# Edge stage of a graph kernel: the source one-hot split into a static weight tile and a short moving tile written at a table's PSUM offset

## Chip, cores and metric

One core of one Trainium2 chip. The metric is device time in microseconds of that core for one execution, lower is better. The program is one launch; the host only lays the inputs out.

## The reference

A graph network over 3125 nodes with 256 features and 50000 edges runs four layers: a three-step GCN, an attention layer, a GIN layer with an MLP, and a two-step GAT. The layers all need two things made from the edges, and the change lies where these are made:

```python
np.random.seed(seed)
src = randint(0, 3125, (50000,))
dst = minimum((3125 * uniform(50000) ** 2.0).astype(int32), 99999)
order = argsort(dst, stable=True)          # edges sorted by destination
src, dst = src[order], dst[order]
edge_attr_64 = normal((50000, 64))

# counts of edges between nodes: the GCN, attention and GIN sums are products with this matrix
A[src, dst] += 1
# edge embedding of the GIN layer, summed over the edges of each destination
e = relu(edge_attr_64 @ ee_w1 + ee_b1)
E = segment_sum(e, dst, 3125)
```

A is not formed in the reference; there the same sums are written as gathers by src and segment sums by dst. The kernel forms it, 3125 x 3125 in 16 bits, and a mask of where it is zero, in DRAM.

## The kernel before

The work is 25 blocks of 125 destination nodes (P = 125, NB = 25). The 50000 edges are 400 tiles of 125 edges, taken two at a time as 200 pairs; since the edges are sorted by destination, a block meets a short window of pairs, and a pair on the border of two blocks is worked in both (223 visits). Two stages are touched.

`stage_windows` (L66) finds for each block the first and the last pair that meets it. VectorE takes the smallest and largest destination of each pair (L128, L129), TensorE spreads them over partitions (L159), VectorE compares and reduces (L137 to L152), and SP writes the table to DRAM and reads it back as one row, `k.windows` (L95, L97). GpSimd fills `k.src_iota`, for 25 chunks of 125 source nodes the number of the node, padded to 128 (L103, L105).

`stage_edges` (L164) loops over blocks and, inside, over the pairs of the window (`Fori(lo, hi)`, bounds in registers that each engine loads from `k.windows`, L213). The engines run in parallel and meet at semaphores; `t` counts pairs over the whole stage. For a pair:

- SP (L256) loads the edge features of the pair, 128 x 250, two slots.
- ScalarE makes `r_hi`, the 16-bit part of relu of the edge MLP (L385), and the 16-bit parts of the next pair's features, `f_hilo` and `f_low` (L376, L377).
- VectorE makes, for each of the two tiles, `dst_hot` (L334, 125 edges x 125 destinations of the block) and `src_hot` (L335, 125 edges x 25 chunks x 128 sources), each by comparing a row of numbers with the edge's number. Then the low part `r_lo` (L338), a copy `sum_hot` of both dst_hot (L341), and the low features of the next pair (L316).
- TensorE multiplies, for each tile, the 25 chunks of src_hot as weights with dst_hot as the moving operand, into 25 areas of 125 columns in seven PSUM banks (L445): fifty matmuls a pair, all at fixed addresses. Then sum_hot with r_hi and r_lo into `esum` (L451, L453), four matmuls, and the edge MLP of the next pair, four matmuls (L425, L427).

Everything that a pair writes for TensorE has one buffer per tile of the pair; the next pair's hots wait for `s_used`.

At the end of a block VectorE makes the mask of the block before (L324) and ScalarE and VectorE move PSUM into `a_out` (L394, L351 to L355). GpSimd stores a_out, the edge sums and the mask (L275, L276, L281). TensorE clears seven banks with a zero matmul each (L438) and goes on.

SP's queue at the start of the stage (L237 to L256) has, in this order: src and dst ids, weights, the load of all of x (L245), the first edge features.

The names of register work in the profile: ALU_OP is one register operation, FUSED_REGOPS a group of them in one instruction, TENSOR_LOAD a load of a register from memory, COMPARE_BRANCH the end of a loop. They stand under an engine's name with a q, its sequencer (PEldq is TensorE's).

Of the kernel before, what the change touches and what calls it, by code (L numbers as in the profile page):

```python
# [15 lines left out]
I32 = mybir.dt.int32  # L16
ALU = mybir.AluOpType
# [4 lines left out]
P = 125  # L22
NB = N // P
# [8 lines left out]
CENTER = 1562  # L32

# [32 lines left out]
def stage_windows(nc, k, dst):  # L66
# [5 lines left out]
    with ExitStack() as ctx:  # L72
# [8 lines left out]
        blk_hi = sb("blk_hi", [NB, 1], F32)  # L81
        pair_id = sb("pair_id", [NB, 2, H], F32)
        meets = sb("meets", [NB, 2, H], F32)
        cand = sb("cand", [NB, 2, 2, H], F32)
        lohi = sb("lohi", [NB, 2], F32)
        lohi_i = sb("lohi_i", [NB, 2], I32)
        s_in, s_tab, s_diag, s_row, s_win, s_out = (sem(x) for x in (
            "w_in", "w_tables", "w_diag", "w_rows", "w_windows", "w_out"))
        rows = k.ps[0:NB, 0, 0:4 * H].rearrange("p (s h) -> p s h", s=4)
        with nc.Block() as block:  # L90
            @block.sync
            def _(sp):
                sp.dma_start(pairs_i[:], dst.rearrange("(p a e) -> p a e", a=2, e=2 * P)).then_inc(s_in, 16)
                sp.wait_ge(s_win, 1)
                sp.dma_start(k.windows_dram, lohi_i[:]).then_inc(s_out, 16)  # L95
                sp.wait_ge(s_out, 16)
                sp.dma_start(k.windows[:, 0:2 * NB], k.windows_dram.rearrange("b s -> (b s)")[None, :]).then_inc(s_out, 16)  # L97
                sp.wait_ge(s_out, 32)

            @block.gpsimd  # L100
            def _(pool):

                pool.memset(k.src_iota[:], 9999.0)  # L103
                pool.drain()
                pool.iota(k.src_iota[:, :, 0:P], pattern=[[P, NB], [1, P]], base=-CENTER, channel_multiplier=0,  # L105
# [5 lines left out]
                pool.iota(blk_hi[:], pattern=[[0, 1]], base=P, channel_multiplier=P,  # L111
                          allow_small_or_imprecise_dtypes=True)
# [9 lines left out]
            def _(dve):  # L122
                dve.memset(ones[:], 1.0)
                dve.memset(k.windows[:, 2 * NB:], 0)
# [10 lines left out]
                dve.drain().then_inc(s_diag, 1)  # L135
                dve.wait_ge(s_row, 1)
                dve.tensor_scalar(meets[:], rows[:, 2:4, :], blk_lo[:, 0:1], None, ALU.is_ge)  # L137
                dve.drain()
                dve.scalar_tensor_tensor(meets[:], rows[:, 0:2, :], blk_hi[:, 0:1], meets[:], ALU.is_lt, ALU.mult)
                dve.drain()  # L140
                dve.scalar_tensor_tensor(cand[:, 0], pair_id[:], float(NPAIR + 1), meets[:], ALU.subtract, ALU.mult)
                dve.tensor_tensor(cand[:, 1], pair_id[:], meets[:], ALU.mult)
                dve.drain()
                dve.tensor_reduce(lohi[:, 0:1], cand[:, 0], AX.XY, ALU.min)
                dve.tensor_reduce(lohi[:, 1:2], cand[:, 1], AX.XY, ALU.max)
                dve.drain()

                dve.tensor_scalar(lohi[:, 0:1], lohi[:, 0:1], float(NPAIR), float(NPAIR - 1), ALU.add, ALU.min)
                dve.drain()
                dve.scalar_tensor_tensor(lohi[:, 1:2], lohi[:, 0:1], 1.0, lohi[:, 1:2], ALU.add, ALU.max)  # L150
                dve.drain()
                dve.tensor_copy(lohi_i[:], lohi[:])  # L152
                dve.drain().then_inc(s_win, 1)

# [9 lines left out]
def stage_edges(nc, k, srcT, dstT, eaT, ee_w1, ee_b1, x):  # L164
# [8 lines left out]
    with ExitStack() as ctx:  # L173
        sb, sem = sb_of(nc, ctx), sem_of(nc, ctx)
        ids_i = sb("ids_i", [P, 2, 2 * NPAIR], I32)
        src_f = sb("src_f", [P, 2 * NPAIR], F32)
        dst_f = sb("dst_f", [P, 2 * NPAIR], F32)
        dst_blk = sb("dst_blk", [P, P], F16)
        src_hot = sb("src_hot", [P, 2, NB, PAD], F16)
        dst_hot = sb("dst_hot", [P, 2, P], F16)  # L180
        sum_hot = sb("sum_hot", [P, 2, P], F16)
        ea = sb("ea", [128, 2, 2 * P], F32)
        f_hilo = sb("f_hilo", [128, 2, P], F16)
        f_low = sb("f_low", [B_LO + 1, 2, P], F16)
# [3 lines left out]
        r_hi = sb("r_hi", [P, 2, D + 1], F16)  # L188
        r_lo = sb("r_lo", [P, 2, D], F16)
# [4 lines left out]
        s_ids, s_w, s_set, s_store, s_mstore = (sem(x) for x in ("e_ids", "e_w", "e_set", "e_store", "e_mstore"))  # L194

        s_ea, s_fhi, s_flo, s_mlp, s_rhi, s_rlo, s_hot, s_acc, s_out_a, s_out_v, s_free, s_masks, s_mfree = (sem(x) for x in (
            "e_ea", "e_fhi", "e_flo", "e_mlp", "e_rhi", "e_rlo", "e_hot", "e_acc", "e_out_a", "e_out_v", "e_free", "e_masks",
            "e_mfree"))
        s_used = [sem("e_used0"), sem("e_used1")]
        s_sumhot = sem("e_sumhot")  # L200

# [5 lines left out]
        def chunk(c):  # L207
            return k.ps[:, c // 4, (c % 4) * P:(c % 4 + 1) * P]

        def next_window(eng, regs, b):  # L210

            for n, reg in enumerate(regs):
                eng.reg_load(reg, k.windows[0:1, 2 * b + n:2 * b + n + 1] if isinstance(b, int)  # L213
                             else k.windows[0:1, bass.ds(b * 2 + n, 1)])

        def window_regs(eng, name):
            regs = [eng.alloc_register(f"{name}_window_{n}") for n in ("lo", "hi")]
            next_window(eng, regs, 0)
            return regs
# [14 lines left out]
        with nc.Block() as block:  # L234
# [51 lines left out]
            def _(dve):  # L286
# [40 lines left out]
                def body(b, first=False):  # L327
# [18 lines left out]
                    if not first:  # L346
                        masks(b - 1)
# [1349 lines left out]
```

## Time and profile before

| | us |
|---|---|
| median of 3 runs | 3532.8 |
| lowest, highest | 3530.82, 3533.75 |
| span of the profiled execution, first to last instruction | 3532.9 |

| engine, over the span | busy us | share | instructions |
|---|---|---|---|
| TensorE matmul (PE) | 3059.7 | 87% | 22966 |
| TensorE weight load (PEld) | 2396.7 | 68% | 22967 |
| VectorE (DVE) | 2462.4 | 70% | 4800 |
| ScalarE (ACT) | 1369.0 | 39% | 2718 |
| GpSimd (POOL) | 81.2 | 2% | 91 |

The profile gives no other time of its execution than the span; it lies 0.1 us above the median of the runs. The edge stage with the windows fills about the first 962 us of the span; the layers after it are not touched by the change. Busy shares over the whole span mix stages with different limits, so the edge stage is read by itself. A matmul's duration in a row is longer than its share of time, because matmuls overlap; their pace is read from the starts.

### The profile page before, as it was taken

The page shows a single profiled execution, that of the slowest core. Times are in us where ns is not written, and L with a number is a line of the kernel's source. Part 1 is how long each engine was busy: PE and PEld are TensorE (multiplying, and loading weights), DVE is VectorE, ACT ScalarE, POOL GpSimd, SP SyncE. Part 2 cuts the span into 40 slices and gives each one's busy share as a digit, 9 for nine tenths or more (in the row PEclk, how much of TensorE's full clock was granted, in tenths as well). Part 3 has the DMA queues.
Part 4 walks back from the last instruction along what each step waited for, and adds up shares of the span by engine and source line. Part 5 has one row for each costly group of instructions (what it writes and reads, how often), then busy time and mean ns, then how long its engine had stood idle before and what let it go on. Part 6 is the DMA issues. An engine that isn't in the chain of part 4 may idle for free. (4 is left out here: it accounts for less than half of the span.)

```text
span 3532.9 us, 69769 instructions
## 1 busy us (share of the span) xinstructions
PE 3059.7 (87%) x22966; PEld 2396.7 (68%) x22967; DVE 2462.4 (70%) x4800; ACT 1369.0 (39%) x2718; POOL 81.2 (2%) x91
## 2 busy tenths in 40 slices
PE   3999999999779999967888795999996789868885
PEld 3999989888746565646677463666664577747674
DVE  4999999999833232268997334665656799769995
ACT  1333333333310000125555113555554566635553
POOL 0000000001100000000000001000000000000000
PEclk9999999999989999988999897999998899979997
DMA  1112222323333333315321333100001533043411
GB/s 59 35 45 72 71 80 83 106 91 107 110 125 124 105 120 111 109 53 182 118 91 43 129 116 105 18 0 0 0 0 52 174 118 98 25 157 119 126 55 37
DMA packets 188096, 297.61 MB, mean 84 GB/s; under 512 B 27008, under 2 KB 166519, under 8 KB 188024
## 3 DMA queue, kind: packets, MB, share of 16 engines
q1 hardware_dynamic: 179624, 253.53, 23.2%
q0 software_dynamic: 8400, 43.21, 3.2%
q8 instruction: 35, 0.57, 0.1%
q14 instruction: 37, 0.30, 0.0%
HBM read 248.73 MB, written 47.96 MB: 84 GB/s over the span
## 5 line engine op out<-in xcount | busy, mean ns | idle before, releaser
L1213 PE MATMUL ps<-h_att,t_p 125*125 125x257 f32 x3750 | 860.9, 388 | 98.9 <-DVE t_p L1170 79.8
L1213 PEld LDWEIGHTS ps<-h_att,t_p 125*125 125x125 f32 x3750 | 691.1, 189 | 261.0 <-DVE t_p L1170 139.5
L445 PE MATMUL ps<-dst_hot,src_hot 125*128 125x125 f16 x11150 | 653.5, 218 | 0.9
L445 PEld LDWEIGHTS ps<-dst_hot,src_hot 125*128 125x128 f16 x11150 | 633.7, 97 | 15.8 <-DVE src_hot L335 12.8
L335 DVE TENSOR_SCALAR src_hot<-src_iota,src_f 125x3200 f16<-125x3200 f16 x446 | 466.6, 1046 | 0.0
L1067 ACT ACTIVATE t_e<-t_rrow,q 125x625 f32<-125x625 f32 x375 | 306.0, 816 | 346.1 <-DVE t_x L1158 339.1
L385 ACT ACTIVATE r_hi<-ps 125x512 f16<-125x512 f32 x223 | 134.7, 604 | 532.3 <-PE ps L427 532.3
L1170 DVE SCALAR_TENSOR_TENSOR t_p<-t_x,t_counts 125x625 f32<-125x625 f32 x375 | 302.0, 805 | 37.5 <-PE ps L1213 26.2
L1158 DVE TENSOR_TENSOR t_x<-t_e 125x625 f32<-125x625 f32 x375 | 301.1, 803 | 37.7 <-ACT t_e L1069 33.6
L627 PE MATMUL ps<-parts_a,a_ring 125*125 125x512 f16 x1250 | 282.4, 383 | 48.7 <-DMA g_bias<-in_L_gnn_b 48.7
L1069 ACT ACTIVATE t_e<-t_rrow,q_slope 125x625 f32<-125x625 f32 x375 | 300.6, 802 | 0.0
L627 PEld LDWEIGHTS ps<-parts_a,a_ring 125*125 125x125 f16 x1250 | 172.2, 138 | 148.2 <-DMA g_bias<-in_L_gnn_b 49.4
L685 DVE TENSOR_TENSOR g_z<-ps,g_z_lo 125x256 f32<-125x256 f32 x75 | 31.8, 425 | 335.1 <-ACT g_z_lo L662 335.1
L1096 DVE SCALAR_TENSOR_TENSOR m_qmax<-m_masks,q,m_qmax 125x625 f32<-125x625 bf16 x288 | 249.3, 866 | 2.7
L662 ACT ACTIVATE g_z_lo<-ps 125x256 f32<-125x256 f32 x75 | 28.8, 384 | 479.9 <-PE ps L629 479.9
L1435 ACT ACTIVATE m_ut<-ps,m_cols 128x125 f32<-128x125 f32 x400 | 145.6, 497 | 69.0 <-PE ps L1355 69.0
L627 PE MATMUL ps<-parts_c,a_ring 125*125 125x512 f16 x625 | 141.0, 383 | 33.5 <-DMA gi_eps<-in_L_gnn_eps 33.5
L1364 PE MATMUL ps<-m_w_hi,m_ut_hi 128*125 128x512 f16 x400 | 153.9, 385 | 0.4 <-ACT m_ut_hi L1435 0.3
L338 DVE SCALAR_TENSOR_TENSOR r_lo<-ps,r_hi 125x512 f16<-125x512 f32 x223 | 153.8, 690 | 0.2 <-ACT r_hi L385 0.2
L1364 PE MATMUL ps<-m_w_lo,m_ut_hi 128*125 128x512 f16 x400 | 152.6, 382 | 0.0
L425 PE MATMUL ps<-w_hi_e,f_hilo 128*125 128x256 f16 x448 | 111.9, 274 | 45.1 <-DVE f_hilo L316 45.1
L627 PE MATMUL ps<-parts_b,a_ring 125*125 125x512 f16 x625 | 141.2, 383 | 6.0 <-DMA g_bias<-in_L_gnn_b 6.0
(219 smaller groups left out, 3874.1 us busy)
## 6 DMA issues: line engine op xcount, KB each, us to landing
a_ring<-a_dram SPq DMA_DIRECT2D x100, 781.2 KB, 4.3
m_masks<-m_dram SPq DMA_DIRECT2D x75, 781.2 KB, 6.2
t_counts<-a_dram SPq DMA_DIRECT2D x75, 781.2 KB, 4.5
ea<-in_eaT SPq DMA_DIRECT2D x224, 125.0 KB, 2.1
a_dram<-a_out POOLq DMA_DIRECT2D x25, 781.2 KB, 4.6
m_dram<-m_out POOLq DMA_DIRECT2D x25, 781.2 KB, 3.8
m_w_in<-in_L_gnn_w SPq DMA_DIRECT2D x8, 512.0 KB, 5.0
xs<-in_x SPq DMA_DIRECT2D x1, 3125.0 KB
```

The lines of the kernel that those rows point to most:

```text
L335: dve.tensor_scalar(src_hot[:, i], k.src_iota[0:P], src_f[:, bass.ds(j * 2 + i, 1)], None, ALU.is_equal).then_inc(s_hot, 1)
L338: dve.scalar_tensor_tensor(r_lo[:], mlp[:], 0.0, r_hi[:, :, 0:D], ALU.max, ALU.subtract).then_inc(s_rlo, 1)
L445: mm = pe.matmul(chunk(c), src_hot[:, i, c, :], dst_hot[:, i, :], start=False, stop=False, skip_group_check=True)
L627: pe.matmul(k.ps[0:P, bank, :], a_ring[0:P, i, c * P:(c + 1) * P], parts[:, c, :], start=(c == 0), stop=False)
L1067: act.activation(e[:, m, 0, :], rrow[:, 0].rearrange("p j n -> p (j n)"), ACT.Exp, bias=k.q[:, c:c + 1])
L1069: act.activation(e[:, m, 1, :], rrow[:, 1].rearrange("p j n -> p (j n)"), ACT.Exp, bias=k.q_slope[:, c:c + 1]).then_inc(s_e, 1)
L1096: dve.scalar_tensor_tensor(qmax[:], chunk(masks, c), k.q[:, c:c + 1], qmax[:], ALU.add, ALU.max).then_inc(s_max, 1)
L1158: dve.tensor_tensor(x[:, c % 2].rearrange("p j n -> p (j n)"), e[:, m, 0, :], e[:, m, 1, :], ALU.max).then_inc(s_x, 1)
L1170: dve.scalar_tensor_tensor(p[:, p_slot(c)], x[:, c % 2], 1.0, chunk(counts, c), ALU.min, ALU.mult).then_inc(s_p, 1)
L1213: mm = pe.matmul(k.ps[0:P, j, 0:D + 1], p[:, p_slot(c), j, :], k.h[:, c, :], start=(c == 0), stop=(c == NB - 1))
L1364: pe.matmul(ps_m[1][:, n, :], ut_hi[:, c, :], part_w[:, c, n * 512:(n + 1) * 512], start=(c == 0 and part_w is w2_hi), stop=False, skip_gr ...
L1435: act.activation(ut_hi[:, c, :] if high else ut[:, l, c, :], ps_u[:, c // 4, c % 4, :], ACT.Relu, bias=cols[:, 2 * l + 1, c:c + 1], scale= ...
```

## The change

The source number of an edge is written as 125 x high + low. The one-hot over low (125 values, padded to 128) no longer depends on the block or the pair in flight: `k.lo_hot` holds it for all 400 tiles and is written once, in stage_windows, by 40 VectorE instructions of ten tiles each. It is TensorE's weight operand. The moving operand `marks` is a one-hot over high (25 values) and 42 destinations, 1050 columns, made with one comparison: the table `t_iota` plus the pair's base, equal to the edge's key 2600 x high + dst. A tile needs seven matmuls, one for each bank, of four chunks x 42 columns (the last of one chunk). The 42 destinations begin at `place`, a table value of block and pair; the matmul writes at that offset inside each area of PSUM, now 126 columns wide. A block in which a pair reaches over more than 42 destinations is worked in three passes, each 42 further on.

Along with it: TensorE loads `place` into a register for each pair; marks, dst_hot, f_hilo, f_low, r_hi and r_lo get two buffers by t % 2; sum_hot goes; the edge MLP of the next pair comes before the sums of this one; features are prepared two pairs ahead; src and dst are read in stage_windows; the load of x moves from SP's queue to GpSimd's; GpSimd loads the table rows of the block after next.

The core of the diff:

```diff
+W, ROW, PASSES = 42, 126, 3
+KEY, FIRST_HIGH = 2600, 13
+MID, MAGIC, LOT = 62, 1.5 * 2 ** 23, 10
 def stage_windows
+                sp.dma_start(ids_i[:, 0], srcT).then_inc(s_ids, 16)
+                sp.dma_start(ids_i[:, 1], dstT).then_inc(s_ids, 16)
...
+                sp.dma_start(k.place_dram, place_i[:].rearrange("b h a -> b (h a)")).then_inc(s_out, 16)
+                sp.dma_start(k.base_dram, base[:].rearrange("b h a -> b (h a)")).then_inc(s_out, 16)
...
-                pool.memset(k.src_iota[:], 9999.0)
-                pool.iota(k.src_iota[:, :, 0:P], pattern=[[P, NB], [1, P]], base=-CENTER, channel_multiplier=0,
+                pool.iota(k.t_iota[:], pattern=[[KEY, NB], [1, W]], base=0, channel_multiplier=0,
...
+                def low_ones(tiles):
+                    for n in tiles:
+                        part = slice(n * LOT, (n + 1) * LOT)
+                        dve.tensor_tensor(k.lo_hot[:, part, :], lo_iota[:].unsqueeze(1).to_broadcast([P, LOT, PAD]),
+                                          low[:, part].unsqueeze(2).to_broadcast([P, LOT, PAD]), ALU.is_equal)
...
+                dve.tensor_scalar(cut[:, 0], ids_i[:, 1], 2000.0, None, ALU.min)
+                dve.tensor_scalar(cut[:, 1], ids_i[:, 1], 1000.0, None, ALU.max)
+                dve.tensor_scalar(high[:], src_f[:], 1.0 / P, MAGIC, ALU.mult, ALU.add)
+                dve.tensor_scalar(high[:], high[:], MAGIC, None, ALU.subtract)
+                dve.scalar_tensor_tensor(low[:], high[:], float(-P), src_f[:], ALU.mult, ALU.add)
+                for n in range(2):
+                    dve.scalar_tensor_tensor(k.key[:, n], high[:], float(KEY), cut[:, n], ALU.mult, ALU.add)
...
                 dve.drain().then_inc(s_win, 1)
+                low_ones(range(2 * NPAIR // LOT))
 def stage_edges, SP
-                sp.dma_start(k.xs[:], x.rearrange("(b p) d -> p b d", p=P)).then_inc(s_x, 16)
 GpSimd
+                pool.dma_start(k.place[:, 1, :], k.place_dram[1:2]).then_inc(s_table, 16)
+                pool.dma_start(k.base[:, 1, :], row_bcast(k.base_dram[1], P, NPAIR)).then_inc(s_table, 16)
+                pool.dma_start(k.xs[:], x.rearrange("(b p) d -> p b d", p=P)).then_inc(s_x, 16)
 VectorE, a pair
-                            dve.tensor_scalar(src_hot[:, i], k.src_iota[0:P], src_f[:, bass.ds(j * 2 + i, 1)], None,
-                                              ALU.is_equal).then_inc(s_hot, 1)
+                            base = table_row(k.base, b)[:, bass.ds(j, 1)]
+                                dve.tensor_scalar(one_of(dst_hot, t, i), dst_blk[:], k.dst_f[:, bass.ds(j * 2 + i, 1)], None,
+                                                  ALU.is_equal)
+                                dve.tensor_scalar(marks_of(t, i), k.t_iota[:], base,
+                                                  k.key[:, int(half == "high"), bass.ds(j * 2 + i, 1)], ALU.add,
+                                                  ALU.is_equal).then_inc(s_marks, 1)
...
-                        dve.tensor_scalar(sum_hot[:], dst_hot[:], 1.0, None, ALU.mult).then_inc(s_sumhot, 1)
 VectorE, the end of a pass
+                        dve.drain()
+                        dve.tensor_scalar(dst_blk[:], dst_blk[:], 4000.0, None, ALU.add)
+                        dve.tensor_scalar(table_row(k.base, b), table_row(k.base, b), float(W), None, ALU.add)
+                        dve.drain()
 TensorE, a pair
-                            for c in range(NB):
-                                mm = pe.matmul(chunk(c), src_hot[:, i, c, :], dst_hot[:, i, :], start=False, stop=False,
+                            t = pe.snap(done)
+                            pe.reg_load(place_reg, table_row(k.place, b)[:, bass.ds(j, 1)])
+                            pe.reg_add(place_reg, place_reg, shift)
+                            place = pe.snap(place_reg, min_val=0, max_val=ROW - W)
+                            for i in range(2):
+                                pe.wait_ge(s_marks, t * 2 + (i + 1))
+                                hot = k.lo_hot[:, bass.ds(j * 2 + i, 1), :].rearrange("p a n -> p (a n)")
+                                for bank in range(7):
+                                    c0, c1 = 4 * bank, min(4 * bank + 4, NB)
+                                    out = k.ps[:, bank, 0:(c1 - c0) * ROW].rearrange("p (c n) -> p c n", n=ROW)
+                                    mm = pe.matmul(out[:, :, bass.ds(place, W)], hot, marks_of(t, i)[:, c0:c1, :], start=False,
+                                                   stop=False, skip_group_check=True)
+                            mm.then_inc(s_used, 1)
+                            pe.wait_ge(s_rlo, t + 1)
+                            edge_mlp(t, 1)
+                            for i in range(2):
+                                pe.matmul(esum, one_of(dst_hot, t, i), one_of(r_hi, t, i), start=False, stop=False,
+                                          skip_group_check=True)
+                                mm = pe.matmul(esum[:, 0:D], one_of(dst_hot, t, i), one_of(r_lo, t, i), start=False,
+                                               stop=False, skip_group_check=True)
+                            mm.then_inc(s_acc, 1)
```

The new helpers pick a buffer by t % 2:

```python
        def one_of(tile, t, i):
            return tile[:, bass.ds(t % 2, 1), i, :].rearrange("p a e -> p (a e)")

        def marks_of(t, i):
            return marks[:, bass.ds(t % 2, 1), i].rearrange("p a c n -> p (a c) n")
```

## Rows read from the trace of the kernel before

**Rows 1.** Windows, edge stage: length, busy us of each engine (instructions), granted clock, DMA share.

```profile
60.00:200.00 140.00, 140.00 (x2213) 138.97 (x2211) 134.56 (x266) 44.29 (x112) 0.00 (x0) 1.00 0.13 34
```

**Rows 2.** Groups, 60 to 955 us: count, busy us, mean ns, idle before.

```profile
L445 PE MATMUL ps<-dst_hot,src_hot 125*128 125x125 f16 x11150 | 653.5, 218 | 0.9
...
L335 DVE TENSOR_SCALAR src_hot<-src_iota,src_f 125x3200 f16<-125x3200 f16 x444 | 464.5, 1046 | 0.0
```

**Rows 3.** Timeline of VectorE over one pair: start us, us, instruction.

```profile
200.55 0.69 DVE L338 SCALAR_TENSOR_TENSOR r_lo<-ps,r_hi 125x512 f16<-125x512 f32 x1
201.16 0.22 DVE L341 TENSOR_SCALAR sum_hot<-dst_hot 125x250 f16<-125x250 f16 x1
201.41 0.42 DVE L316 SCALAR_TENSOR_TENSOR f_hilo<-ea,f_hilo 64x250 f16<-64x250 f16 x1
201.90 0.26 DVE L334 TENSOR_SCALAR dst_hot<-dst_blk,dst_f 125x125 f16<-125x125 f16 x1
202.07 1.05 DVE L335 TENSOR_SCALAR src_hot<-src_iota,src_f 125x3200 f16<-125x3200 f16 x1
...
204.20 0.69 DVE L338 SCALAR_TENSOR_TENSOR r_lo<-ps,r_hi 125x512 f16<-125x512 f32 x1
```

**Rows 4.** Timeline of TensorE over the same pair.

```profile
202.48 0.28 PE L451 MATMUL ps<-r_hi,sum_hot 125*125 125x257 f16 x1
...
203.37 2.93 PE L445 MATMUL ps<-dst_hot,src_hot 125*128 125x125 f16 x50
...
206.14 0.27 PE L451 MATMUL ps<-r_hi,sum_hot 125*125 125x257 f16 x1
```

**Rows 5.** Sequencer of TensorE by line, 204 to 211: ns min/median/max, first and last start.

```profile
L440 PEldq COMPARE_BRANCH  x2: 76/142/208, 205.7 to 209.4; - x2
L441 PEldq FUSED_REGOPS  x1: 50/50/50, 206.0 to 206.0; - x1
L443 PEldq ALU_OP  x1: 36/36/36, 207.4 to 207.4; - x1
L455 PEldq FUSED_REGOPS  x2: 85/85/85, 205.4 to 209.0; - x2
...
L431 PEldq ALU_OP  x1: 36/36/36, 209.5 to 209.5; - x1
L431 PEldq COMPARE_BRANCH  x1: 219/219/219, 209.6 to 209.6; - x1
L431 PEldq FUSED_REGOPS  x1: 160/160/160, 209.9 to 209.9; - x1
L213 PEldq TENSOR_LOAD <-windows x2: 300/304/307, 210.1 to 210.6; - x2
L213 PEldq FUSED_REGOPS  x1: 56/56/56, 210.5 to 210.5; - x1
L435 PEldq FUSED_REGOPS  x1: 47/47/47, 210.9 to 210.9; - x1
```

**Rows 6.** Groups of VectorE after the edge stage: an operation with two per-partition operands.

```profile
L735 DVE TENSOR_SCALAR p_xin<-xs,mean,rstd 125x256 f32 x20 | 8.1, 407 | 0.1
```

**Rows 7.** The same view: an operation with a broadcast operand.

```profile
L527 DVE TENSOR_TENSOR first_g<-xs,dinv_lo 125x1280 f32<-125x1280 f32 x5 | 7.3, 1486 | 0.1
```

**Rows 8.** Line 629 over the whole span: sequencer instructions of its matmuls.

```profile
L629 PEldq FUSED_REGOPS  x80: 55/55/65, 1033.4 to 2127.3; - x80
```

**Rows 9.** Timeline of the opening: start, us, instruction, idle before it and releaser.

```profile
8.58 0.23 DVE L131 CAST ident<-ident 125x125 f16<-125x125 f32 x1 [3.05 <-POOLq L119]
...
19.59 0.27 DVE L287 MEMSET w_in_e<- 64x256 f32 x1 [5.25 <-PEq L90]
...
54.99 0.41 ACT L376 ACTIVATE f_hilo<-ea 128x250 f16 x1 [34.23 <-DMA ea<-in_eaT]
```

**Rows 10.** Timeline of VectorE at a block boundary.

```profile
277.30 0.42 DVE L316 SCALAR_TENSOR_TENSOR f_hilo<-ea,f_hilo 64x250 f16<-64x250 f16 x1
...
281.31 0.26 DVE L334 TENSOR_SCALAR dst_hot<-dst_blk,dst_f 125x125 f16<-125x125 f16 x1
```

More of the change, by code:

```diff
@@ L16 @@
 I32 = mybir.dt.int32
+U16 = mybir.dt.uint16
 ALU = mybir.AluOpType
@@ L81, in stage_windows @@
         blk_hi = sb("blk_hi", [NB, 1], F32)
+        blk_end = sb("blk_end", [NB, 1], F32)
         pair_id = sb("pair_id", [NB, 2, H], F32)
         meets = sb("meets", [NB, 2, H], F32)
+        begin = sb("begin", [NB, 2, H], F32)
+        end = sb("end", [NB, 2, H], F32)
         cand = sb("cand", [NB, 2, 2, H], F32)
[L85 to L88, printed above, removed]
+        wide = sb("wide", [NB, 1], F32)
+        fits = sb("fits", [NB, 1], F32)
+        lohi = sb("lohi", [NB, 3], F32)
+        lohi_i = sb("lohi_i", [NB, 3], I32)
+        place_i = sb("place_i", [NB, H, 2], I32)
+        base = sb("base_w", [NB, H, 2], F32)
+        ids_i = sb("ids_i", [P, 2, 2 * NPAIR], I32)
+        src_f = sb("src_f", [P, 2 * NPAIR], F32)
+        high = sb("src_high", [P, 2 * NPAIR], F32)
+        low = sb("src_low", [P, 2 * NPAIR], F16)
+        cut = sb("dst_cut", [P, 2, 2 * NPAIR], F32)
+        lo_iota = sb("lo_iota", [P, PAD], F16)
+        s_in, s_tab, s_diag, s_row, s_win, s_out, s_ids = (sem(x) for x in (
+            "w_in", "w_tables", "w_diag", "w_rows", "w_windows", "w_out", "w_ids"))
         rows = k.ps[0:NB, 0, 0:4 * H].rearrange("p (s h) -> p s h", s=4)
@@ L187, in stage_edges @@
         w_low = sb("w_low_e", [128, D], F16)
-        r_hi = sb("r_hi", [P, 2, D + 1], F16)
-        r_lo = sb("r_lo", [P, 2, D], F16)
+        r_hi = sb("r_hi", [P, 2, 2, D + 1], F16)
+        r_lo = sb("r_lo", [P, 2, 2, D], F16)
         zero = sb("zero_e", [P, 512], F16)
@@ L276, in _ @@
                     pool.dma_start(dram(k.e_dram, b), e_out[:]).then_inc(s_store, 16)
+                    if more:
+                        pool.dma_start(table_row(k.place, b), k.place_dram[bass.ds(b + 2, 1)]).then_inc(s_table, 16)
+                        pool.dma_start(table_row(k.base, b), k.base_dram[bass.ds(b + 2, 1)].to_broadcast([P, NPAIR])
+                                       ).then_inc(s_table, 16)
                     pool.wait_ge(s_store, b * 32 + 32)
                     pool.sem_inc(s_free, 1)
+                    if more:
+                        pool.wait_ge(s_table, b * 32 + 64)
+                        pool.sem_inc(s_tabled, 1)
                     pool.wait_ge(s_masks, b + 1)
@@ L283, in _ @@
                     pool.sem_inc(s_mfree, 1)
+                with pool.Fori(0, NB - 2) as b:
+                    body(b, True)
+                for b in range(NB - 2, NB):
+                    body(b, False)
+                pool.wait_ge(s_x, 16)
             @block.vector
@@ L459, in in_steps @@
+                edge_mlp(pe.snap(done), 0)
+                body(0, begin=True)
+                with pe.Fori(1, NB) as b:
+                    body(b)
 def in_steps(eng, step, tail):
```

281 lines of the change are left out of this document (154 added, 127 removed).

## The prediction

> **What bounds the kernel now.** I read the stretches by engine first, then the groups of the edge stage, then the timeline of one pair of edge tiles on VectorE and on TensorE, and last the instructions that TensorE's sequencer carries out itself. In a stretch of the edge stage TensorE is busy for 140 of 140 us and VectorE for 134.6, at a granted clock of 1.00 (2.4 GHz) [rows 1]: two engines stand at their limit together. The stage handles 223 pairs (the 11150 matmuls of L445 are 223 times 50) [rows 2]. On VectorE a pair runs from r_lo at 200.55 to the next r_lo at 204.20, a period of 3.65 us, without a hole [rows 3]. On TensorE the pair from 202.48 to 206.14 is eight wide matmuls in 0.89 us and fifty narrow ones in 2.77 us, 55 ns each, [rows 4]. Whoever cuts only one of the two gains nothing.
>
> The fourth reading decides this case. TensorE's sequencer, which hands matmuls to the array, does loop and address arithmetic too, one instruction at a time. At a block boundary it does seven of them in a row: they start at 209.5 and the seventh starts at 210.9; the six before it take 0.036+0.219+0.160+0.307+0.056+0.300 = 1.08 of those 1.4 us, so about 0.055 us passes between two [rows 5]. An addition that takes 0.036 therefore occupies the sequencer for 0.09, a fused group of register operations of 0.055 for 0.11. Today this is hidden, because the fifty matmuls of L445 have fixed addresses: a pair costs only seven such instructions (the four loop rows of [rows 5], L443's standing for four alike), some 0.48 + 7 x 0.055 = 0.87 us of 3.65.
>
> **What the change does to that, part by part.**
>
> The array's work falls. Fifty matmuls of 125 columns become fourteen, twelve of 168 columns and two of 42. At 55 ns per 125 columns, 168 take 74 ns; the two short ones are put at 55, since each still loads 128 weight columns. That is 12 x 74 + 2 x 55 = 1.0 us, and with the eight wide ones (0.89) 1.9 us a pair instead of 3.65.
>
> VectorE's work falls. The two src_hot tiles of 3200 elements (1046 ns) become two marks of 1050; sum_hot goes. From dst_hot to src_hot (0.26 us for 125 elements, 1.05 for 3200) an element costs 0.26 ns [rows 2, 3], so 1050 take 0.50; marks has a second per-partition operand, and the only such row takes 407 ns for 256 elements [rows 6], which leaves the rate open. At the rate of the slow TENSOR_TENSOR row, 1486 ns for 1280 [rows 7], it would be 1.25 to 1.37. Both ends stay; I take 0.55, nearest to src_hot, which has the same widths and form of operation. Instructions overlap by some 0.09 (dst_hot, 0.26 long, is left after 0.17), so a pair is 0.61 (r_lo) + 0.49 (low features) + 2 x 0.17 + 2 x 0.46 = 2.4 us, or 3.9 to 4.1 at the slow end [rows 3].
>
> The sequencer's work rises, and no row shows all of it. Every new matmul has addresses in registers: weights at j, marks at t % 2 and a bank, PSUM at place and a bank. The nearest row is L629, whose matmuls with one such operand in a loop each come with one fused group, 80 for 80, of 55 ns [rows 8]; its address is four operations. A marks address beyond the parts that repeat is an addition, a scaling and a base, and so is a PSUM place. For the first tile of a pair that makes six operations in a group, 0.08 us (between L629's 0.055 and the 0.160 of L431); for the second tile the places repeat and three remain, 0.055. With the pause: 7 x 0.135 + 7 x 0.11 = 1.72 us. The eight wide matmuls, now double-buffered by t % 2, need a group each, some 0.065 + 0.055, with the remainders 1.05. The place is fetched by a register load of 0.30 with an address and an addition around it: 0.30 + 0.10 + 0.05 + 3 x 0.055 = 0.62. The loop and the waits stay at 0.87. Handing over 22 matmuls with their loads I put at 0.2. Sum: 1.72 + 1.05 + 0.62 + 0.87 + 0.2 = **4.5 us a pair**. From below: one plain addition for each of 22 matmuls, 22 x 0.09, plus 0.6 + 0.87 + 0.2 gives 3.7. From above: a second group of 0.11 for eight of the 22 gives 5.4. I keep 3.7 and 5.4 as ends. 4.5 is above the array's 1.9 and VectorE's 2.4, so it sets the period: +0.85 x 222 = **+189 us**. The other engines then wait for TensorE, and their waits (marks for a free slot, r_lo for r_hi) have two microseconds to spare.
>
> The opening grows. After the windows VectorE writes the 400 low one-hots in 40 instructions of 1280 elements with a broadcast operand. The row that does this with the same 1280 elements, in 32-bit, takes 1486 ns [rows 7], 1.41 from start to start with the overlap above: 40 x 1.41 = 56 us, in front of the barrier, with nothing beside it but small transfers. The bound from below is half of it, 28, if 16-bit operands go twice as fast. The Trainium skill (Vector Engine (DVE) Microarchitecture Reference, section on performance modes) lets two 16-bit sources run at two elements a cycle only if they step by one, and reports a repeated element in one of them as running at one a cycle. By that rule the 56 us stand and without its exception it would be 28; no row here has a 16-bit operation of that form. The other new small operations (keys, places, bases), about twenty of 0.23 to 0.41 us like those of [rows 6, 9], I put at 7 us. VectorE's wait of 3.05 for GpSimd's tables goes with the two large ones, and its 5.25 of waiting for the window transfers now lies beside the one-hots: -8 [rows 9]. And a stall goes: the first edge features arrive at 54.99, after 34 us in which ScalarE waited for them [rows 9], because the load of xs is issued ahead of them on the same queue; xs moves to GpSimd's queue, and the ids are read a stage earlier. About 7 us of weight loads and set-up stay, so -27. Sum of the opening: 56 + 7 - 8 - 27 = **+28 us** (0 to 35).
>
> The block boundaries: 4.0 us from low features to dst_hot [rows 10] against 0.5 inside a block. VectorE gets two more small copies, a base update, three more drains and a register load, some 1.6 us; with TensorE's sequencer as the bound, VectorE does most of it while it would wait anyway, and the third register load (0.36 with its pause) falls partly into the eviction. I take 0.1 to 0.3 each, **+5 us** for 24, and up to 38 if VectorE is the bound. The two table rows that GpSimd loads for the block after next add two issues to its chain; the row is due a whole block (four pairs, over 10 us) later, so I cost them at nothing; if blocks shrank to 10 us, a landing after the a_dram store would show as a wait at the start of a block, a few microseconds each. The feature loads keep their size, one a pair, two ahead now: nothing.
>
> Sum against the profiled execution: 3532.9 + 189 + 28 + 5 = **3755 us**. The span is 3532.9, the median of the runs 3532.8, so the same sum holds for it. By the ends of the period, 3.7 to 5.4, the time is 3575 to 3955.
>
> **The rivals.**
>
> *The sequencer is hidden and VectorE sets the pace* (faster). If the address arithmetic of the 22 matmuls is a quarter of what I count (addresses shared between the matmuls of a bank row, or the pause hidden under the matmuls handed over), the period is VectorE's 2.4 us. Then 222 x -1.25 = -277, the opening +28, the boundaries +38: **3322 us**, and up to 3430 where the sequencer still holds it at 2.9. The point of decision is a sequencer time of 3.5 us a pair. For it: the array's and VectorE's sums are well founded; against it: L629 pays a group for every register-addressed matmul [rows 8], and the seven instructions of [rows 5] show the pause each time. Chance 0.29.
>
> *Marks run at one element a cycle* and the sequencer is hidden: period 4.0, 222 x 0.35 = 78, +28 + 38: **3677 us**. For it only the open reading of [rows 6]; against it the 16-bit src_hot, which has the same form but one operand. Chance 0.05.
>
> *Break-even*: sequencer near 3.5 us, which the opening just eats: **3530 us**. Chance 0.04.
>
> *The change does not do what it says*: a block in which a pair reaches over more than 42 destinations would be worked three times. From the reference's inputs the destinations thin out to 50000/6250 = 8 edges per node at the top end, so 250 edges reach over some 31 nodes, 34 at most inside a block: every block has one pass, and the pairs stay 223. Chance below 0.01, counted with the forecast.
>
> **How the numbers follow.** The forecast, sequencer-bound, has 0.62; with slow marks 0.67 is slower by over 0.2% (about what a measurement of this kernel can tell from no change), 0.29 faster, 0.04 within. Its own range is 3575 to 3955. Eight in ten needs two thirds of the faster rival as well: 3335 to 3960.
>
> **What would show it.** Right: in the edge stage TensorE busy near 40 to 55%, VectorE near 55%, neither full; TensorE idle between the matmuls of one tile with no engine named as releaser (issue); a period from r_lo to r_lo near 4.5; fused register groups on every line of new matmuls, some thirty sequencer instructions a pair; the low one-hots near 1.41 apart. Wrong: VectorE back to back at 2.4, or marks of 1.3 us; a period under 3.5 refutes the count of the sequencer's work. The first dst_hot should come some 28 us later than now; if it comes at the same time, the one-hots ran at double rate.

## The result and the profile after

The changed kernel takes 3860.6 us (median of 4 runs, 3859.3 to 3862.66) against 3531.8 before: a ratio of 1.0932, 95% interval 1.0916 to 1.0947. The forecast was 3755, in a range of 3335 to 3960. The span of the profiled execution is 3859.5, 326.6 more than before.

Windows of the edge stage, after, in the columns of [rows 1]:

```profile
60.00:200.00 140.00, 91.95 (x474) 65.01 (x474) 73.14 (x158) 29.13 (x71) 5.09 (x3) 0.64 0.17 48
200.00:400.00 200.00, 171.61 (x898) 121.64 (x898) 106.91 (x259) 51.71 (x125) 5.14 (x9) 0.53 0.14 40
```

VectorE fell from 96% [rows 1] to 53%, near the 55% of the forecast. TensorE still shows 171.6 of 200, and the clock column says most of the reason: 0.53, the lower of its two levels (1.2 GHz) nearly throughout, where [rows 1] had 1.00. The wide matmuls now follow each other at 0.21 us, before at 0.11, so "busy" no longer means "bound". VectorE and TensorE over one pair (the rows that answer to [rows 3, 4]):

```profile
375.08 0.69 DVE L434 SCALAR_TENSOR_TENSOR r_lo<-ps,r_hi 125x512 f32 x1 [1.70 <-ACT r_hi L488]
375.80 0.41 DVE L403 SCALAR_TENSOR_TENSOR f_hilo<-ea,f_hilo  x1
...
377.06 0.56 DVE L430 TENSOR_SCALAR marks<-t_iota,base,key 125x1050 uint16 x1 [0.15 <-issue]
...
379.94 0.69 DVE L434 SCALAR_TENSOR_TENSOR r_lo<-ps,r_hi 125x512 f32 x1 [1.70 <-ACT r_hi L488]
```

```profile
375.40 2.38 PE L560 MATMUL ps<-marks,lo_hot 125*128 x14 [0.41 <-issue]
...
377.88 0.47 PE L530 MATMUL ps<-w_hi_e,f_hilo 128*125 128x256 f16 x1
...
378.78 0.42 PE L566 MATMUL ps<-r_hi,dst_hot 125*125 x1
378.99 0.42 PE L568 MATMUL ps<-r_lo,dst_hot 125*125 x1
...
380.25 2.37 PE L560 MATMUL ps<-marks,lo_hot 125*128 x14 [0.41 <-issue]
```

The period is 4.86 us, and TensorE's array waits 0.41 us between pairs for nothing that has a name ("issue"). TensorE's sequencer over one period, by line (columns of [rows 5]):

```profile
L560 PEldq FUSED_REGOPS  x15: 46/74/112, 375.3 to 380.0; - x15
...
L549 PEldq COMPARE_BRANCH  x1: 214/214/214, 378.9 to 378.9; - x1
L549 PEldq FUSED_REGOPS  x1: 209/209/209, 379.2 to 379.2; - x1
L551 PEldq TENSOR_LOAD <-place x1: 302/302/302, 379.5 to 379.5; - x1
L552 PEldq FUSED_REGOPS  x1: 56/56/56, 379.9 to 379.9; - x1
```

With the other lines these are 32 instructions where [rows 5] gave seven, and between two of them lie 58 ns, or 79 where the first one's matmul goes out in between. They fill the period: from 200 to 280 us no two neighbouring instructions of the sequencer lie more than 0.13 us apart. The opening and one block boundary follow (they answer to [rows 9, 10]; the first row is a group, its last columns are busy us, mean ns and idle before):

```profile
L153 DVE TENSOR_TENSOR lo_hot<-lo_iota,src_low 125x1280 f16<-125x1280 f16 x40 | 56.2, 1481 | 0.1
```

```profile
73.04 0.27 DVE L377 MEMSET w_in_e<- 64x256 f32 x1 [0.38 <-PEq L107]
...
85.12 0.41 ACT L477 ACTIVATE f_hilo<-ea  x1 [10.91 <-DMA ea<-in_eaT]
...
384.26 0.42 PE L568 MATMUL ps<-r_lo,dst_hot 125*125 x1
...
384.71 1.89 ACT L497 CAST a_out<-ps 128x1000 f16<-128x1000 f32 x2 [4.36 <-PE ps L568]
...
387.36 3.17 PE L546 MATMUL ps<-zero_e 125*128 125x512 f16 x7 [2.68 <-ACT a_out L497]
...
390.31 1.96 PE L560 MATMUL ps<-marks,lo_hot 125*128 x14
```

Where the 327 us lie, by the starts of r_lo (a boundary is what its step and the steps behind it take above a period):

| term | forecast | measured |
|---|---|---|
| 222 periods | +189 (4.5 each) | +259 (4.68 in block 0, 4.85 later; before 3.65) |
| opening | +28 | +40 (first r_lo at 97.1, before 59.8; +3 in block 0) |
| 24 boundaries | +5 | +29 (4.52 above a period, before 3.32) |
| later stages | 0 | -2 |
| sum | +222 | +327 |

### The profile page after: what moved, and what is told of

It reads as the page before. It is cut to its first block and busy times, and to the rows that moved or that the text cites. A ratio compares the mean times of both kernels' runs of the same rounds, so it can differ in the third digit from the quotient of the medians.

```text
span 3859.5 us, 60742 instructions
## 1 busy us (share of the span) xinstructions
PE 3163.5 (82%) x14938; PEld 2250.2 (58%) x14939; DVE 2311.6 (60%) x4710; ACT 1372.8 (36%) x2720; POOL 88.4 (2%) x141
## 5 line engine op out<-in xcount | busy, mean ns | idle before, releaser
L560 PE MATMUL ps<-marks,lo_hot 125*128 x3122 | 485.1, 301 | 139.7 <-issue 112.2
L560 PEld LDWEIGHTS ps<-marks,lo_hot 125*128 x3122 | 327.2, 106 | 350.4 <-issue 243.1
L488 ACT ACTIVATE r_hi<-ps 125x512 f32 x223 | 134.1, 601 | 755.0 <-PE ps L532 730.0
L434 DVE SCALAR_TENSOR_TENSOR r_lo<-ps,r_hi 125x512 f32 x223 | 153.9, 690 | 342.9 <-ACT r_hi L488 342.9
L530 PE MATMUL ps<-w_hi_e,f_hilo 128*125 128x256 f16 x448 | 189.5, 426 | 100.5 <-DVE f_hilo L403 78.5
L430 DVE TENSOR_SCALAR marks<-t_iota,base,key 125x1050 uint16 x446 | 246.7, 553 | 25.0 <-issue 13.5
L566 PE MATMUL ps<-r_hi,dst_hot 125*125 x446 | 180.2, 406 | 0.0
L532 PE MATMUL ps<-w_low_e,f_low 97*125 97x256 f16 x448 | 179.2, 402 | 0.0
L568 PE MATMUL ps<-r_lo,dst_hot 125*125 x446 | 177.8, 400 | 0.0
## 6 DMA issues: line engine op xcount, KB each, us to landing
xs<-in_x POOLq DMA_DIRECT2D x1, 3125.0 KB, 37.8
```

The lines of the kernel that those rows point to most:

```text
L430: dve.tensor_scalar(marks_of(t, i), k.t_iota[:], base, k.key[:, int(half == "high"), bass.ds(j * 2 + i, 1)], ALU.add, ALU.is_equal).then_i ...
L530: pe.matmul(mlp[:, i], one_of(f_hilo, t + n, i), w_hi[:], start=True, stop=False, skip_group_check=True)
L532: mm = pe.matmul(mlp[:, i], one_of(f_low, t + n, i), w_low[0:B_LO + 1], start=False, stop=True, skip_group_check=True)
L560: mm = pe.matmul(out[:, :, bass.ds(place, W)], hot, marks_of(t, i)[:, c0:c1, :], start=False, stop=False, skip_group_check=True)
L566: pe.matmul(esum, one_of(dst_hot, t, i), one_of(r_hi, t, i), start=False, stop=False, skip_group_check=True)
```

## The experiments

**Is it the sequencer? Two loads more, first try.**

```diff
+ pe.reg_load(spare, k.windows[0:1, n:n + 1])    (n = 0, 1; spare is read by nobody)
```

> The changed kernel with two more register loads for each pair on TensorE's sequencer, into a register that nobody reads; the array and VectorE get nothing more to do. A load of the changed kernel holds the sequencer 0.302 us and 0.058 passes to the next instruction, so 0.72 us a pair are added. If the sequencer sets the period (theory): 4.85 becomes 5.57 us, 223 x 0.72 = +160, 4021 us (3990 to 4050). If the array at its half clock, or the round through r_hi and r_lo, sets it (rival): the loads lie in the idle time and the time stays at 3861, up to 3880.

Measured: 3868.4, +8. That looks like the rival, but the trace of block 0 holds one load for each pair and no other, as the changed kernel does:

```profile
L554 PEldq TENSOR_LOAD <-place x36: 296/302/310, 113.4 to 281.8; - x36
```

The unused loads are not in the program that ran, so the run says nothing on the question, and its +8 has no explanation here. The second try uses the value.

```diff
+ pe.reg_load(nought, k.windows[0:1, 3 * NB + n:3 * NB + n + 1])
+ pe.reg_add(place_reg, place_reg, nought)
```

> The changed kernel with two more register loads for each pair on TensorE's sequencer, this time of a value that is used: a zero that is added to the place. (In the first try the trace of the pair held the same 33 sequencer instructions and the same single load: the two loads were not in the program.) Theory, the sequencer sets the period: 2 x (0.302 + 0.058) = 0.72 for the loads and 0.05 to 0.15 for the additions, 0.8 us a pair, 223 x 0.8 = +178: 4035 us (4010 to 4070). Rival, the sequencer has slack: 3861 to 3880.

Measured: 4026.1, +165 (the 33 instructions in the expectation are 32). The loads are there, two for each pair, and the period of block 0 is 5.57 where it was 4.68 (5.55 in the two rows shown):

```profile
L554 PEldq TENSOR_LOAD <-windows x66: 297/304/312, 101.4 to 282.0; - x66
```

```profile
203.78 0.69 DVE L434 SCALAR_TENSOR_TENSOR r_lo<-ps,r_hi 125x512 f32 x1 [2.75 <-ACT r_hi L488]
209.33 0.69 DVE L434 SCALAR_TENSOR_TENSOR r_lo<-ps,r_hi 125x512 f32 x1 [2.72 <-ACT r_hi L488]
```

Later blocks go from 4.85 to 5.75. Two loads at 0.304 + 0.058 and their additions (0.10 and 0.07 in the trace) come to 0.90 us, so the period pays for the sequencer's new work in full. Over 222 periods that is +200; the 24 boundaries gave 32 of it back (3.20 above a period in place of 4.52). The other way round:

**The place's load taken out.**

```diff
- pe.reg_load(place_reg, table_row(k.place, b)[:, bass.ds(j, 1)])
  ...
- pe.matmul(out[:, :, bass.ds(place, W)], ...
+ pe.matmul(out[:, :, 0:W], ...
```

> The changed kernel without the table of places on TensorE: no register load for a pair, and marks matmuls write at offset 0 of each area (leaves out the placement of the counts; the clearing matmuls write a constant instead of 0). Weights and marks keep register addresses, the array keeps its work. Theory: the sequencer loses a load (0.302 + 0.058), the group after it (0.056 + 0.058), about 0.15 of the table row's address in the 24 later blocks, and 7 x 0.025 of the first tile's groups, 0.8 us a pair: period 4.05, 222 x 0.8 = -178, 3683 us (3650 to 3730). Rival (array at half clock or the round through r_hi and r_lo): 3840 to 3861.

Measured: 3695.0, -166, with a period of 4.00 in block 0 and 4.01 later (one step is shown). Both times lie within 10% of the 178 that the count of register work gave. The granted clock changed along with it, from 0.53 to 0.91 between 200 and 400 us; whether the clock alone moves the period is the next question.

```profile
199.21 0.69 DVE L434 SCALAR_TENSOR_TENSOR r_lo<-ps,r_hi 125x512 f32 x1 [1.17 <-ACT r_hi L488]
...
203.24 0.69 DVE L434 SCALAR_TENSOR_TENSOR r_lo<-ps,r_hi 125x512 f32 x1 [1.20 <-ACT r_hi L488]
```

**Is it the half clock?** These runs add matmuls with fixed addresses: work for the array, next to none for the sequencer. The first adds eight a pair, the second four.

```diff
+ for n in range(8):      (4 in the second run)
+     pe.matmul(k.ps[:, n % 6, :], zero[:, 0:128], zero[:], start=False, stop=False)
```

> The changed kernel with eight more matmuls a pair, zeros added to the sums, 512 columns each, between the marks matmuls and the edge MLP. Fixed addresses, so the sequencer gets almost nothing (8 x about 0.02 us), the array 8 x 0.213 = 1.7 us at 2.4 GHz, 3.4 at 1.2 GHz. Theory (the sequencer sets the period, and the granted clock of 0.55 in the edge stage follows from the array's idle time): the granted clock rises above 0.8, the period stays at 4.85 to 5.0, and the clearing matmuls at 24 block boundaries fall from 3.0 to 1.5 us: 3861 - 36 = 3825 (3815 to 3880). Rival (the array at its half clock already sets the period): the array's work grows and the period goes to 5.5 at full clock or 7 at half clock, 4000 us or more.

> The changed kernel with four zero matmuls of 512 columns a pair in place of the eight of e2_fill: 0.85 us of array work more at 2.4 GHz. The array then needs 1.9 + 0.85 = 2.75 us of a period of 4.85 at full clock, 3.5 + 1.7 = 5.2 at half clock. Theory (the sequencer sets the period, the clock follows the array's work): with the edge MLP only 0.85 us later the round over ScalarE and VectorE stays below the sequencer's 4.85, the period stays; if the clock comes up, the clearing falls by 1.5 us at each boundary and the added matmuls of a block's last pair cost 0.85: 24 x -0.65 = -16, 3845 us (3838 to 3862). If the clock stays at half: period 5.2 or more, 3930.

Measured: 3911.7 and 3869.3. The same stretch of block 0, first after, then with eight, then with four:

```profile
110.00:285.00 175.00, 154.14 (x811) 111.39 (x811) 91.68 (x223) 44.88 (x113) 0.00 (x0) 0.51 0.11 29
```

```profile
110.00:285.00 175.00, 168.99 (x1107) 107.49 (x1106) 91.14 (x221) 43.91 (x111) 0.00 (x0) 0.99 0.11 29
```

```profile
110.00:285.00 175.00, 145.01 (x963) 94.53 (x962) 91.99 (x223) 45.08 (x113) 0.00 (x0) 0.98 0.11 29
```

The clock came up as expected, from 0.51 to 0.99 and 0.98, and the period of block 0 stayed: 4.68, 4.70, 4.67. So the half clock does not set it. The median group of L560 takes 74 ns at both clocks (the changed kernel, then with eight):

```profile
L560 PEldq FUSED_REGOPS  x552: 46/74/117, 110.1 to 284.9; - x184
```

```profile
L560 PEldq FUSED_REGOPS  x551: 46/74/117, 110.1 to 285.0; - x184
```

The Trainium skill (TensorE: Matmul & The Clock Gate, section "Wait — 56ns, not 53.3ns?") says that the sequencer keeps its own clock whatever the array does; these rows agree. My times were missed, though. With eight, the later blocks go to 5.03:

```profile
404.18 1.11 PE L560 MATMUL ps<-marks,lo_hot 125*128 x7 [0.17 <-issue]
405.48 0.95 PE L560 MATMUL ps<-marks,lo_hot 125*128 x7 [0.20 <-issue]
406.27 1.89 PE L564 MATMUL ps<-zero_e 125*128 125x512 f16 x8
407.99 0.27 PE L530 MATMUL ps<-w_hi_e,f_hilo 128*125 128x256 f16 x1
...
408.77 0.27 PE L571 MATMUL ps<-r_lo,dst_hot 125*125 x1
```

The marks still come at the sequencer's pace (2.1 us for fourteen, at full clock), and the added 1.7 us and the wide matmuls come behind them. The sequencer is no longer without a pause: it stands still for 0.26 us ahead of its first group for the next marks (408.92), where without the added matmuls 0.06 pass. Here array and sequencer make the period together. With four the period stays within 0.02, yet the boundaries cost 4.92 above it, not less than 4.52. The clearing takes 2.13 us on average (1.68 to 3.17) where it took 3.14, and the marks come 0.5 us sooner behind the last sums of a block, but from these marks to the next pair's 4.95 us pass where 4.26 did.

**The opening: low one-hots in the loop.**

```diff
- low_ones(range(2 * NPAIR // LOT))
+ dve.tensor_scalar(one_of(lo_hot, t, i), k.lo_iota[:], k.low[:, bass.ds(j * 2 + i, 1)], None, ALU.is_equal)
```

> The changed kernel with the low one-hots made in the loop, for each tile 128 elements by one comparison with the edge's number, into two buffers by t % 2, and not for all 400 tiles ahead of the barrier. VectorE gets 2 x 0.17 to 2 x 0.26 us a pair, TensorE the same number of register operations. Theory (VectorE has two microseconds to spare, the 56 us of the opening are all on the path): the first r_lo comes 56 us earlier, the period stays at 4.85: 3861 - 56 = 3805 (3795 to 3820). Rival (VectorE's part lies in a round with TensorE and ScalarE that is nearly as long as the sequencer's period, as the 5.03 us with eight matmuls added suggests): 0.2 to 0.35 more in each of 198 periods, 3845 to 3875.

Measured: 3791.8, -69. The first r_lo comes at 47.8, 49 us earlier; the rest is the period, 4.71 in place of 4.85 in the later blocks. Of these 0.14 us, 0.09 are one ALU_OP of L560 (0.032 + 0.058) that is gone, as the weights are now addressed by t % 2. VectorE takes its two new instructions a pair without lengthening it.

**The kernel before, with the load of x in 25 pieces.**

```diff
- sp.dma_start(k.xs[:], x.rearrange("(b p) d -> p b d", p=P)).then_inc(s_x, 16)
+ pool.dma_start(k.xs[:, bass.ds(b, 1), :], rows[:, bass.ds(b, 1), :]).then_inc(s_x, 16)
```

> The kernel before, with one thing of the change done alone and otherwise: the load of x leaves SP's queue and goes to GpSimd's, one block of 125 nodes (125 KB) at the start of each block of the edge stage, not in one piece. The first features no longer stand behind 3.1 MB; they arrived at 54.99 and could at about 27. If that wait is all that holds the first pair (theory): 3531.8 - 28 = 3504 (3498 to 3512). If the 25 small loads disturb the feature loads or GpSimd's stores (rival): half of it, 3515 to 3525. If something else holds the opening: 3532.

Measured: 3513.2, ratio 0.9946 (0.9929 to 0.9962), -20. The first r_lo comes at 34.7, 25 us earlier; in the profiled execution 4 us are lost again, 3.2 of them behind the last r_lo. The stall was real, and the change took away only a part of it: its one piece of 3.1 MB on GpSimd's queue takes 37.8 us to land, and beside it the first two feature loads take 6.8 and 7.4 us (78.33 to 85.09 to 92.49). In the lean kernel below, with x in pieces, they take 2.7 and 2.4, and ScalarE waits 6.89 us for its first features in place of the 10.91 above.

**Narrow one-hots without register addresses.** One buffer each for marks, features, r_hi, r_lo and dst_hot, released tile by tile; low one-hots in the loop; x in pieces.

```diff
- pe.matmul(out[:, :, bass.ds(place, W)], hot, marks_of(t, i)[:, c0:c1, :], ...
+ pe.matmul(out[:, :, bass.ds(place, W)], lo_hot[:, i, :], marks[:, i, c0:c1, :], ...
  ...
- pe.matmul(mlp[:, i], one_of(f_hilo, t + n, i), w_hi[:], ...
+ pe.matmul(mlp[:, i], f_hilo[:, i, :], w_hi[:], ...
```

> Both one-hots narrow as in the changed kernel, but every operand on one fixed address as in the kernel before: marks, dst_hot, features, r_hi and r_lo single, the low one-hots made in the loop for each tile, released tile by tile; only the PSUM place is in a register, so the second tile's matmuls repeat the first one's addresses. x is loaded block by block on GpSimd's queue. Theory (the register addresses, not the narrow matmuls, made the change slow): the sequencer has 15 instructions a pair in place of 33, about 2.6 us; VectorE has 2 x (0.17 + 0.47) + 2 x 0.17 + 0.61 + 0.49 = 2.7, so the period is 2.7 to 3.0 against 3.65 before: 198 x -0.75 = -149, boundaries +25, opening -18, the later stages +4: 3394 us (3350 to 3450), faster than both. Rival (the marks matmuls with a register place cost 0.15 us each whatever the buffers, or the array at its half clock needs 3.5 us): period 3.5 to 3.7, 3510 to 3560.

Measured: 3394.8, ratio 0.9606 (0.959 to 0.9622). Of the 139 us between the two profiled spans, 24 lie in the opening, where x in pieces has its part, and 9 behind the last r_lo. A window of the edge stage (columns of [rows 1]), a pair on VectorE, and the sequencer's groups for its marks matmuls:

```profile
60.00:200.00 140.00, 121.97 (x1088) 98.39 (x1087) 135.22 (x402) 60.24 (x149) 2.15 (x4) 1.00 0.19 52
```

```profile
400.64 0.68 DVE L419 SCALAR_TENSOR_TENSOR r_lo<-ps,r_hi 125x512 f16<-125x512 f32 x1
401.35 0.42 DVE L385 SCALAR_TENSOR_TENSOR f_hilo<-ea,f_hilo 64x250 f16<-64x250 f16 x1
401.80 0.25 DVE L409 TENSOR_SCALAR lo_hot<-lo_iota,src_low 125x128 f16<-125x128 f16 x1
402.06 0.56 DVE L411 TENSOR_SCALAR marks<-t_iota,base,key 125x1050 f16<-125x1050 uint16 x1
...
403.49 0.69 DVE L419 SCALAR_TENSOR_TENSOR r_lo<-ps,r_hi 125x512 f16<-125x512 f32 x1
```

```profile
L540 PEldq FUSED_REGOPS  x7: 46/46/51, 400.2 to 401.0; - x7
```

There are seven groups for fourteen matmuls and 15 sequencer instructions a pair, the sequencer pauses for 0.5 us of each pair, and VectorE is busy for 135 of 140 us. The period is 2.75 in block 0 and 2.94 on average later. This is the rival "VectorE sets the pace", reached by taking the addresses away. Boundaries now cost some 6.5 above a period.

**The boundary.** Loads of the window moved; in the lean kernel also the mask.

```diff
  def window: - next_window(eng, regs, b + 1)
  TensorE, behind the clearing matmuls: + next_window(pe, regs, b + 1)
  VectorE, behind the loop over pairs: + next_window(dve, regs, b + 1)
  lean2 only, VectorE: masks(b - 1) from ahead of the eviction to the start of the block
```

> The changed kernel; only the three register loads of the next block's window move: on TensorE from ahead of the clearing matmuls to behind them, on VectorE from the start of a block to the end of its pairs. Theory for the block boundary (5.1 us above a period, against 3.45 before: the loads, 0.3 us alone and up to 0.8 where three engines load at once, hold back the clearing until 387.35 though the first eviction ended at 385.70, and the clearing takes 3.17 us at the half clock): up to 1.6 us less at each of 24 boundaries, 1.0 to 1.6 since the marks of VectorE come next: 3861 - 24 to - 39, 3822 to 3837. Rival (the half clock and the evictions alone make the boundary): 3855 to 3865.

> The lean kernel with a shorter block boundary: the window's register loads moved as in e8_loads_moved, and VectorE makes the mask of a block at the start of the next block's turn and not between the last pair and the eviction. In the lean trace the last sums end at 416.4, the mask runs to 418.1, the evictions start at 418.3, the clearing at 419.4, the first marks matmul at 422.7. Theory (the boundary is this chain: mask 1.9, eviction 1.0, clearing): evictions start 1.9 us earlier; the mask's 1.0 comes back on VectorE ahead of the next marks, the loads' 1.9 leave it: boundary 8.56 to about 6.9, 24 x -1.7 = -41: 3354 us (3340 to 3375). Rival (VectorE's marks, now behind the mask, and the clearing at half clock keep the boundary): 3385 to 3400.

Measured: 3873.2 (+12) and 3414.9 (+20): both the wrong way. The clearing does start 1.1 us after the sums (459.87; in the changed kernel 2.7), but the sequencer works in order: the loads now stand behind the clearing's waits, and then the place's load, so the marks matmuls start 1 us after the clearing has ended. (The profile names the marks as what they waited for, but these were there by 462.5; the last of the three loads ended at 462.8, the place's at 463.6.)

```profile
459.87 3.21 PE L548 MATMUL ps<-zero_e 125*128 125x512 f16 x7 [1.08 <-ACT a_out L499]
464.02 1.14 PE L563 MATMUL ps<-marks,lo_hot 125*128 x7 [0.95 <-DVE marks L430]
```

On average the marks still come 0.3 us sooner behind the sums than in the changed kernel, but again the next pair's come later, 4.87 us behind them where it was 4.26. Of the 14 us between the two profiled spans 8 lie at the boundaries and 6 behind the last r_lo.

Now one load of three values stands in the place of the three loads; the lean kernel gets this load and the moved mask, and its load stays at its old place.

```diff
- for n, reg in enumerate(regs): eng.reg_load(reg, k.windows[0:1, bass.ds(b * 3 + n, 1)])
+ eng.reg_load(regs, k.windows[0:1, bass.ds(b * 3, 3)])
```

> The changed kernel; each engine loads the three values of a block's window with one register load in place of three, at the same place. (Moving the three loads behind the clearing gave +12 us: they then stood between the clearing and the first marks matmul.) Theory (at a boundary the loads are on the path wherever they stand; 0.78 + 0.82 + 0.30 us and their address groups hold the clearing back from 385.70 to 387.35): two loads and two groups less, 1.2 to 1.5 us at each of 24 boundaries: 3861 - 29 to - 36, 3825 to 3832. Rival (the boundary is set by the eviction and by the clearing at half clock, and the loads only fill the wait): 3855 to 3865.

> The lean kernel with one register load for the window at its old place, and the mask of a block made at the start of the next block's turn on VectorE, behind that load, not ahead of the eviction. In the trace of lean2 the eviction on ScalarE did start with the end of the sums (427.94, 427.98), but VectorE's eviction came 1.7 us later, behind its three loads, and the three loads and the place stood between the clearing and the first marks matmul on TensorE. Theory (with the loads at their old place only the gain of the mask is left, and one load in place of three shortens VectorE's way to the marks by 0.6 to 1.5 us): boundary 8.56 to 6.6 to 7.7, 24 x -0.9 to -2.0: 3395 - 22 to - 48, 3347 to 3373. Rival (the mask costs as much behind the eviction as ahead of it): 3385 to 3400.

Measured: 3853.5 (-7, of which 4 in the opening) and 3365.2, ratio 0.9531 (0.9515 to 0.9547), faster than both kernels. In the changed kernel one load gained little, since it takes as long as the three together. Loads of a window by TensorE at the boundaries, changed kernel, then with one load:

```profile
L268 PEldq TENSOR_LOAD <-windows x69: 295/756/907, 293.4 to 1229.9; - x69
```

```profile
L267 PEldq TENSOR_LOAD <-windows x24: 774/1994/2036, 290.0 to 1251.7; - x24
```

In the lean kernel the 30 us lie mostly at the boundaries (lean, then with load and mask changed):

```profile
419.37 3.21 PE L527 MATMUL ps<-zero_e 125*128 125x512 f16 x7 [2.49 <-ACT a_out L479]
422.70 1.51 PE L540 MATMUL ps<-marks,lo_hot 125*128 125x168 f16 x14
```

```profile
321.76 1.68 PE L525 MATMUL ps<-zero_e 125*128 125x512 f16 x7 [1.34 <-ACT a_out L477]
...
325.14 1.52 PE L538 MATMUL ps<-marks,lo_hot 125*128 125x168 f16 x14 [1.70 <-DVE marks L411]
```

TensorE stands still for a shorter time ahead of the clearing, and the granted clock in these two clearings is 0.52 and 1.00. The clearing takes 1.68 us at each of the 24 boundaries, where it took 2.81 on average, and it no longer ends last: VectorE's marks, now behind the mask, do. So the marks matmuls come 1.0 us sooner behind the sums of the block before (4.83 in place of 5.87), 25 us for 24 boundaries. Load and mask were changed in one run, so their shares are not known.

## Why the prediction was right, and where it was short

**The mechanism held.** The sequencer's register work sets the period: it has no pause in it, two loads more cost 165, one load with its addresses less gave 166, and the full clock left it where it was. All three terms of the sum fell short, so no error cancelled another. The marks run at 0.55 as taken, the forty one-hots at 1.41 from start to start (56.2 for 40, the term of 56). On the one-hots the Trainium skill's rule that was cited there (Vector Engine (DVE) Microarchitecture Reference, section on performance modes) agrees: no double rate for 16-bit operands with a repeated element, 1481 ns here where the 32-bit row of [rows 7] has 1486.

**Period: 4.85, not 4.5.** Fourteen groups for the marks were put at 0.135 and 0.11 with a pause of 0.055; they measure 0.152 and 0.125, as the pause behind a group that lets a matmul out is 0.079: 1.94 in place of 1.72. The place's table row needs a group of 209 ns that I had at 0.10: 0.74 in place of 0.62. The eight wide ones are 1.12, not 1.05. The rest is about 1.05, close to the 1.07 that loop, waits and handing over were put at, but 0.26 of it is an address that was not in the sum, a group of 112 ns and an ALU_OP on L560, each with its pause.

**Opening: +40, not +28.** Up to the barrier the opening grew by 53 us (the first memset behind it is at 73.04, in [rows 9] at 19.59) where 56 + 7 - 8 = 55 was put. The step that failed is "a stall goes, -27": from the barrier to the first r_lo the time fell by 16 only, as the load of x still slows the feature loads from its new queue, and block 0 lost 3 more.

**Boundaries: +29, not +5.** "VectorE does most of it while it would wait anyway" looked at the wrong engine. The clearing at half clock was not in the sum (3.17 us, in the kernel before 2.15), and of the window's loads only the third was, at 0.36, where a load takes up to 0.9. How the 1.2 us a boundary divide between them stays open: neither moving nor merging the loads nor a full clock gave it back by itself.

**The rivals.** In this kernel neither VectorE's pace nor slow marks came about (the prediction's slow end for VectorE adds up to 3.8 to 4.0, not 3.9 to 4.1; its 4.0 lies in both). That the sequencer's work would be shared or hidden was put at 0.29; the lean kernel shows where it is true: with fixed operands the second tile's seven matmuls need no group at all.

**The signs.** A fall of the granted clock stood nowhere in the prediction, and two of its signs went wrong with it: TensorE is busy for 86%, not 40 to 55%, and at the half clock it is idle between pairs, not between the matmuls of a tile. The half clock cost no measurable time in the period, only because another limit was above it. The other signs came: VectorE at 53%, 32 sequencer instructions a pair, one-hots 1.41 apart.

## What to carry to other kernels

Here a matmul was cheap only where its addresses did not change: a register-addressed one occupied TensorE's sequencer for 0.125 to 0.152 us, nearly twice the 0.077 at which those of the lean kernel's second tile, which need no group, follow each other at full clock. So a change that makes matmuls fewer and double-buffers their operands by a loop counter can lose both gains. Count the sequencer's instructions as one counts an engine's, and keep registers to the one operand that needs them. When an experiment adds work, look in its trace whether the work is there before its time is read.

## What the runs showed that I had not expected

A register load takes 0.30 us inside a block and up to 0.9 at a boundary, and 1.99 in the median for three values in one load there. The slow ones of the changed kernel lie where TensorE, ScalarE and VectorE load at the same time while PSUM is moved out; when the three overlap behind that, a load takes 0.27 to 0.32 again. The cause stays open: some loads of the lean kernel take 0.9 with no other beside them. And a TensorE that shows 88% busy can be waiting for its sequencer: at a granted clock of 0.51 it was busy for 154 of 175 us, at 0.98 and with four more matmuls a pair for 145, at the same period.
